# Masked attention: context rows in chunks of 128 neighbouring keys, exponentials in key order

**Profiler page.** How to read it: one execution, slowest core, us unless ns; L and a number is a source line. 1 busy time by engine, 2 the same in 40 slices (tenths; PEclk the granted TensorE clock), 3 DMA queues, 4 the chain that set the end, 5 groups by cost and what they waited for, 6 DMA issues and landing times. The chain is left out here.

```text
span 1461.2 us, 44628 instructions
## 1 busy us (share of the span) xinstructions
PE 1234.3 (84%) x17559; PEld 870.8 (60%) x17559; DVE 981.4 (67%) x2332; ACT 800.0 (55%) x1312; POOL 512.5 (35%) x546
## 2 busy tenths in 40 slices
PE   5895999999999999999986599978968967661895
PEld 2672466666666666666665367756754644351795
DVE  3786788888888888888870556656754533237796
ACT  1563387777777777787765522233544654442122
POOL 4724666666666667766600300003310000012000
PEclk9896599999999999999998599989987998875898
DMA  5201333323333333223210200009203999811301
GB/s 145 64 0 58 111 113 113 113 95 108 99 95 113 113 113 108 94 91 103 92 35 2 87 1 1 0 10 265 71 17 93 271 237 257 212 65 80 90 2 26
DMA packets 61592, 137.43 MB, mean 94 GB/s; under 512 B 24816, under 2 KB 34400, under 8 KB 60544
## 3 DMA queue, kind: packets, MB, share of 16 engines
q1 hardware_dynamic: 61440, 135.18, 31.6%
HBM read 92.65 MB, written 0.95 MB: 64 GB/s over the span
## 5 line engine op out<-in xcount | busy, mean ns | idle before, releaser
L1034 DVE TENSOR_REDUCE c_thirds<-c_ring 112x1 f32<-112x500 f32 x768 | 484.8, 674 | 110.9 <-PE c_ring L917 108.0
L1114 ACT ACTIVATE c_P<-c_psE 125x896 f32<-125x896 f32 x384 | 349.7, 919 | 121.4 <-PE c_psE L960 119.4
L960 PE MATMUL c_psE<-c_Qst,c_Kst 64*125 64x112 f16 x3072 | 169.3, 230 | 17.0 <-ACT c_P L1114 9.1
L972 PE MATMUL c_psO<-c_P,c_V 125*32 125x168 f32 x3072 | 169.6, 314 | 0.0
L960 PEld LDWEIGHTS c_psE<-c_Qst,c_Kst 64*125 64x125 f16 x3072 | 119.1, 135 | 75.3 <-ACT c_P L1114 46.5
L917 PE MATMUL c_ring<-c_Kst,c_Qst 64*112 64x500 f16 x768 | 158.8, 392 | 5.7 <-DVE c_thirds L1034 2.8
L870 POOL TENSOR_TENSOR c_k_hi<-c_keys_f,c_one 128x500 f16<-128x500 f32 x93 | 95.0, 1022 | 194.6 <-ACT c_keys_f L1093 154.1
L679 POOL TENSOR_TENSOR c_ctx_lo<-c_ctx_f,c_ctx_hi 128x500 f16<-128x500 f32 x96 | 109.3, 1139 | 7.5
L975 PE MATMUL c_psO<-c_P,c_V 125*32 125x56 f32 x3072 | 108.7, 214 | 0.0
L873 POOL TENSOR_TENSOR c_k_lo<-c_keys_f,c_k_hi 128x500 f16<-128x500 f32 x93 | 105.6, 1136 | 7.3
L975 PEld LDWEIGHTS c_psO<-c_P,c_V 125*32 125x32 f32 x3072 | 100.4, 111 | 10.3
(11 more groups left out here) (327 smaller groups left out, 2490.7 us busy)
## 6 DMA issues: line engine op xcount, KB each, us to landing
c_ctx_f<-in_ctxT SPq DMA_DIRECT2D x32, 750.0 KB, 4.3
c_Kst<-c_k_hi SPq DMA_DIRECT2D x64, 375.0 KB
c_ctxT<-in_ctxT SPq DMA_DIRECT2D x32, 750.0 KB, 24.6
c_rows<-in_ctx SPq DMA_DIRECT2D x32, 672.0 KB
c_Kst<-c_k_lo SPq DMA_DIRECT2D x32, 375.0 KB
m_spread<-m_flat SPq DMA_DIRECT2D x8, 392.0 KB, 7.4
c_mask<-in_mask SPq DMA_DIRECT2D x32, 82.0 KB
c_rows<-in_ctx SPq DMA_DIRECT2D x32, 78.0 KB
```

The lines of the kernel that those rows point to most:

```text
L960: mm = nc.tensor.matmul(psE[0:CHUNK, units.slot(h, unit), half, PT * g:PT * (g + 1)], Kst[u][rows, g, CHUNK * c:CHUNK * (c + 1)], Qst[u][r ...
L972: nc.tensor.matmul(psO[R * g:R * g + R, 0:3, 0:S], V3[:, h, c, g, :], P[:, c % P_SLOTS, g, 0:3 * S], start=(c == 0), stop=(c == CHUNKS - 1 ...
L1034: nc.vector.tensor_reduce(thirds[:, tile, third:third + 1], ring[k % Units.RING][0:PT, 0:THIRD], AX.X, ALU.max).then_inc(max_read, 1)
L1114: nc.scalar.activation(P[:, c % P_SLOTS, :, :].rearrange("p g (a n) -> p a g n", a=2), psE[0:CHUNK, units.slot(u % 2, ("exp", c)), :, 0:2 ...
```

**Old kernel.**

| what | value |
|---|---|
| time, median of 3 runs (lowest to highest) | 1462.32 us (1459.37 to 1465.71) |
| profiled execution: its time / span in the trace | 1463.04 us / 1461.2 us |
| busy share PE, DVE, ACT, POOL | 84%, 67%, 55%, 35% |
| mean granted clock of TensorE | 0.905 |
| masked attention, scores of pair 0 to last sum | about 1106 to 1298 us |
| rows: transfers of 672 KB and 78 KB | 32 of each |

**Reference program.**

```python
def _L1_xattn_ref(query, key, value, mask, Wq, bq, Wk, bk, Wv, bv):
    Q = jnp.einsum('nkm,dm->nkd', query, Wq) + bq
    Kp = jnp.einsum('nkm,dm->nkd', key, Wk) + bk
    V = jnp.einsum('nkm,dm->nkd', value, Wv) + bv
    scores = jnp.einsum('nqd,nkd->nqk', Q, Kp) / jnp.sqrt(jnp.float32(DQ))
    scores = jnp.where(mask, jnp.float32(-1000000000.0), scores)
    w = jax.nn.softmax(scores, axis=2)
    return jnp.einsum('nqk,nkd->nqd', w, V)

x = _layernorm(x + _L1_xattn_ref(x, ctx, ctx, mask, ...), axis=-1)   # ctx: 32 x 1500 x 128
```

**Modification.** The rows are laid out by 11 chunks of 128 neighbouring keys and one of 92: key 128c + p lies in chunk c on partition p. For each batch one transfer brings the 11 full chunks, of which each partition takes 11 separate pieces of 512 bytes, and a second transfer brings the last 92 keys. The transposes, the copies to PTr and the sums go by the new sizes; the third copy of a pair is split in two. The exponential reads and writes the keys in their order.

```diff
--- before.py
+++ after.py
@@ -1393,13 +1393,14 @@
 
 
     SLOTS = 4
-    EVEN = 112
+    FULL = SK // 128
+    LAST = SK - 128 * FULL
 
     def __init__(self, core, ctx):
         sb, ps, sem = tools(core.nc, ctx)
         self.dram = core.dram
         self.ctxT = sb("c1_ctxT", [128, self.SLOTS, 2, SK])
-        self.rows = sb("c1_rows", [CHUNK, self.SLOTS, 2, CHUNKS, D])
+        self.rows = sb("c1_rows", [128, self.SLOTS, 2, self.FULL + 1, D])
         self.ctx_loaded, self.rows_loaded = ([sem(f"c1_{n}_loaded{v}") for v in range(self.SLOTS)] for n in ("ctx", "rows"))
 
     def load_columns(self, eng, t, u):
@@ -1408,9 +1409,10 @@
 
     def load_rows(self, eng, t, u):
         for b in range(2):
-            keys = self.dram["ctx"][2 * t + b].rearrange("(p c) d -> p c d", c=CHUNKS)
-            for part in (slice(0, self.EVEN), slice(self.EVEN, CHUNK)):
-                eng.dma_start(self.rows[part, u, b, :, :], keys[part]).then_inc(self.rows_loaded[u], 16)
+            keys, to = self.dram["ctx"][2 * t + b], self.rows[:, u, b, :, :]
+            eng.dma_start(to[:, 0:self.FULL, :], keys[0:128 * self.FULL].rearrange("(c p) d -> p c d", p=128)
+                          ).then_inc(self.rows_loaded[u], 16)
+            eng.dma_start(to[0:self.LAST, self.FULL, :], keys[128 * self.FULL:SK]).then_inc(self.rows_loaded[u], 16)
 
 
 def masked_attention(core, held):
@@ -1429,12 +1431,13 @@
         q_bk = sb("c1_q_bk", [128, PAIRS])
         qk_pair = sb("c1_qk_pair", [128, 2, 2, QP])
         ctxT, rows = held.ctxT, held.rows
+        sizes = [128] * held.FULL + [held.LAST]
         mask_words = sb("c1_mask", [128, SLOTS, SK // 4], I32)
         mask = mask_words[:].rearrange("p u w -> p (u w)").bitcast(U8).rearrange("p (u n) -> p u n", u=SLOTS)
         masked = sb("c1_masked", [128, SK])
         P = sb("c1_P", [128, 2, SK])
         weights = sb("c1_weights", [128, 2, SK])
-        PTr = sb("c1_PTr", [CHUNK, CHUNKS, 128])
+        PTr = sb("c1_PTr", [128, CHUNKS, 128])
         top, down, total, rden = (sb(f"c1_{n}", [128, 2]) for n in ("top", "down", "total", "rden"))
         O = sb("c1_O", [128, D])
         OT = sb("c1_OT", [128, 2, S])
@@ -1528,8 +1531,8 @@
                     for k in range(3):
                         wait_pos(pe, t_moved, 3 * (t - 2) + k + 1)
                         for c in range(4 * k, 4 * k + 4):
-                            mm = nc.tensor.transpose(psT[0:CHUNK, k, (c % 4) * 128:(c % 4 + 1) * 128],
-                                                     weights[:, 1 - h, CHUNK * c:CHUNK * (c + 1)], core.ident[:])
+                            mm = nc.tensor.transpose(psT[0:sizes[c], k, (c % 4) * 128:(c % 4 + 1) * 128],
+                                                     weights[:, 1 - h, 128 * c:128 * c + sizes[c]], core.ident[:])
                         mm.then_inc(t_ready, 1)
                 if has(t, 2, PAIRS + 2):
                     pe.wait_ge(ot_moved, t - 1)
@@ -1544,8 +1547,8 @@
                         if c % 4 == 0:
                             pe.wait_ge(t_moved, 3 * (t - 1) + c // 4 + 1)
                         for b in range(2):
-                            mm = nc.tensor.matmul(psO[QP * b:QP * (b + 1), 0:D], PTr[:, c, QP * b:QP * (b + 1)],
-                                                  rows[:, v, b, c, :], start=(c == 0),
+                            mm = nc.tensor.matmul(psO[QP * b:QP * (b + 1), 0:D], PTr[0:sizes[c], c, QP * b:QP * (b + 1)],
+                                                  rows[0:sizes[c], v, b, c, :], start=(c == 0),
                                                   stop=(c == CHUNKS - 1), skip_group_check=True)
                     mm.then_inc(o_ready, 1)
 
@@ -1618,15 +1621,17 @@
                     wait_pos(act, o_ready, t - 1)
                     for k in range(3):
                         act.wait_ge(t_ready, 3 * (t - 1) + k + 1)
-                        nc.scalar.copy(PTr[:, 4 * k:4 * k + 4, :].rearrange("p c q -> p (c q)"),
-                                       psT[0:CHUNK, k, :]).then_inc(t_moved, 1)
+                        full = min(4, held.FULL - 4 * k)
+                        moved = nc.scalar.copy(PTr[:, 4 * k:4 * k + full, :].rearrange("p c q -> p (c q)"),
+                                               psT[:, k, 0:128 * full])
+                        if full < 4:
+                            moved = nc.scalar.copy(PTr[0:held.LAST, held.FULL, :], psT[0:held.LAST, k, 128 * full:128 * full + 128])
+                        moved.then_inc(t_moved, 1)
                 if has(t, 0, PAIRS):
                     act.wait_ge(down_made, t + 1)
                     wait_pos(act, rden_made, t - 1)
                     wait_pos(act, t_ready, 3 * (t - 1))
-                    nc.scalar.activation(weights[:, h, :].rearrange("p (c q) -> p q c", c=CHUNKS),
-                                         P[:, h, :].rearrange("p (q c) -> p q c", c=CHUNKS), ACT.Exp,
-                                         bias=down[:, h:h + 1], scale=scale,
+                    nc.scalar.activation(weights[:, h, :], P[:, h, :], ACT.Exp, bias=down[:, h:h + 1], scale=scale,
                                          accum_out=total[:, h:h + 1]).then_inc(p_made, 1)
 
             in_steps(act, 0, PAIRS + 2, *loop, step)
```

**Forecast.** The prediction took the full DMA engines to bound the middle of masked attention. Rows 12 us plus exponential 3 us made 15 us less, shaded to 13: 1449 us, range 1436 to 1477.

**After the run.** The kernel now needs 3.4% less time.

| | before | after |
|---|---|---|
| time, median (lowest to highest) | 1461.27 us (1459.37 to 1465.71) | 1410.68 us (1409.87 to 1410.93) |
| ratio, 95% interval | | 0.9656 (0.9628 to 0.9683) |
| span of the profiled execution | 1461.2 us | 1408.0 us |
| rate of the transfers, 1150 to 1200 us | 238 GB/s | 333 GB/s |
| packet of the columns (6000 bytes), 1150 to 1200 us: median / mean | 406 / 397 ns | 229 / 258 ns |

The account below looks back on a forecast made before the run.

Parts of the forecast that it names:

- What bounds the stage: Masked attention, between first and last pairs: full DMA engines are the limit, some 13 us a pair; one pair's serial chain under 9.
- What the new rows would bring: Masked attention's row loads: 512-byte packets at 280 to 301 GB/s instead of 243 save about 1.0 us a pair, 12 us.
- The sign that was there before: Masked attention: 243 GB/s where rows dominate, 380 where columns do, so the rows are the slow part; a pair some 13 us.
- The exponential: Masked attention: falls from 3095 to 1502 ns, hidden in the middle, worth about 1.5 us at each end.
- The feared way to be slower: Masked attention's rows: 64 KB steps and more packets bring 190 GB/s, 1.8 us more a pair, 1480 us; slower 0.21.

**Why the prediction was wrong: the main cause was the cut over partitions.**

- **What bounds the stage.** The prediction said that the transfers limit the middle of masked attention, with the DMA engines full at 238 to 250 GB/s and a pair of batches at some 13 us. Right: with the transfers as after and the exponential as before the kernel took 1417.6 us, with only the exponential changed 1453.8 us, against 1459.9 us of the kernel before in both.
- **What the new rows would bring.** This step failed. The prediction saw the rows' stretch at 243 GB/s and the columns' at 380, put the gap down to the rows' packets of 6144 bytes, and let 512-byte packets save 1.0 us of a pair's rows and nothing of its columns. Measured by the mean packet, spread over 16 engines, a pair's rows went from 6.7 us (15.6 packets of 428 ns) to 5.2 us (188 of 27.9 ns), its untouched columns from 6.4 us (16 of 397 ns) to 4.1 us (16 of 258 ns), and its mask from 0.8 to 0.5 us. So 1.5 us came from the rows and 2.5 us, which the prediction left out, from the columns and the mask; 4.0 us for each of 12 pairs are 48 us, and the new loads alone gave 42 (1459.9 to 1417.6 us), as the computing, at 8.4 us a step, limits that kernel.
- **The sign that was there before.** The two rates of the prediction don't add up to its own pair: rows at 243 GB/s take 6.3 us, columns and mask at 380 take 4.5, together 10.8 us and not 13. The missing 2 to 3 us are mostly columns slowed in the mixture: in the kernel before, their packets took a median of 235 ns from 1134 to 1138 us, where they were four fifths of the column and row bytes, and 406 ns from 1150 to 1200 us.
- **Packet size matters only under the cut.** With 128 partitions in a transfer and pieces of 5632 bytes the kernel took 1408.2 us at 362 GB/s, with the change's 512 bytes 1410.7 us at 333 GB/s: the short packets lose rate, and the times agree within their intervals. With the transfer cut into 112 and 16 partitions, short packets won 23 us (1458.6 to 1435.7 us, from different rounds). So shorter packets, which the prediction counted on, do gain where the cut stays, and nothing of that is left once the cut is gone. (The kernels with 5632-byte pieces leave out the sorting of the keys that such pieces need. Done by the strided exponential again, it would cost some 7 us, by the changed kernel with that stride put back.)
- **The main cause, which the prediction didn't name, is the cut over partitions.** A batch's rows were loaded in transfers of 112 and 13 partitions, and now in one of 128 and a small one of 92: two transfers both times. With everything as after but the big transfer cut into 112 and 16 partitions, the kernel took 1435.7 us with 512-byte packets and 1458.6 us with 5632-byte packets; uncut it took 1410.7 and 1408.2 us. With long packets, as before, the cut alone costs 50 us, more than the 43 us that the new loads gained with the same short exponential (1453.8 to 1410.7 us).
- **Why the cut hurts.** The transfers of the stage ran at 362 GB/s uncut, at 240 with a cut at 112 and at 208 with a cut at 64, all with pieces of 5632 bytes. This is the order that the Trainium skill leads one to expect: "SBUF — State Buffer", section "Door 1: The DMA port swizzle", says that DMA reaches the partitions over 16 ports in groups of four, partitions 0 to 63 over only 8 of them, and "DMA: Bandwidth & Descriptors", section "The descriptor swizzle", that in a 128-partition transfer each engine writes one port. By that, 7 partitions for an engine can't be two whole groups of four, and a cut at 64 leaves each of the two transfers 8 of the 16 ports. How the partitions fall to the engines, and which engine waits for which, no run here shows: that the cut is the cause is shown, the ports are argued.
- **The exponential.** It fell to 1545 ns, as forecast (1502). Its worth was put at 3 us and measured at 6.1 us with the old loads (interval 4 to 9) and at about 7 us with the new ones (1417.6 less 1410.7, from different rounds). With the new loads the middle is limited by computing, at 7.9 us a step up to 1193 us, and at 8.4 us with the exponential put back to its stride, so it isn't hidden there.
- **The feared way to be slower.** Packets at steps of 64 KB in memory were to bring the rows to 190 GB/s. Loaded ahead, columns and rows together ran at 314 to 349 GB/s (990 to 1020 us); what is lost against long packets is 29 GB/s in the stage, and as those differ in size and in step at once, it may be either.

**What to carry to other kernels.**

Look at the number of partitions of a transfer before the size of its packets: when the DMA engines are full and yet below the rate that another transfer reaches, compare how both are cut over partitions. Here a regrouped layout that fills all 128 partitions, with a small rest apart, was worth 42 us of 1460 by itself, and a cut into two even halves was worse than an uneven one (1476.6 against 1458.6 us). Where the cut has to stay, the size of the packets counts: under it short ones were 23 us faster than long ones. And add up the parts of a transfer-limited step at the rates that you read: if the sum falls short of the step, the parts slow each other, and the cure of one may speed up all. A badly cut transfer of long packets also slows well cut ones in flight with it, so its price can't be read from its own stretch alone.

**What the runs showed of the hardware.**

- Packets of 6000 bytes that no kernel changed took a median of 229 ns beside uncut rows in 512-byte packets, 406 ns beside rows of 6144 bytes on 112 and 13 partitions, 394 ns beside rows of 5632 bytes on 112 and 16, and 456 ns beside such rows on 64 and 64. Beside 512-byte rows cut at 112 they stayed at 229 ns, with a mean of 281 against 258.
- Packets of 512 bytes reached 19 GB/s on one engine against 26 for 5632 bytes, and cost 29 of 362 GB/s in the stage, where half of the bytes went by them; in time that was within the intervals (1410.7 against 1408.2 us).
- Under the cut at 112 partitions short packets lost less than long ones: 333 to 271 GB/s (27 to 33 ns a packet) against 362 to 240 (215 to 378 ns). Why was not tried.
- The exponential of 1500 elements takes 3095 ns when it is written at a stride of 125 elements of 4 bytes, and 1545 ns without. With the stride put back alone it was 3104 ns.
- TensorE's granted clock was 1.00 from 1150 to 1200 us in the kernel after, which keeps it at work (46.4 of the 50 us busy), and 0.93 before (38.5 of 50). A product of the scores took 782 ns on average before and 585 ns after.
